# Half of the adjacency scatters moved beside the first convolution of a graph network, with hand-overs by four node tiles

## The edit

NOW goes from 3 to 2. The first 392 chunks of 128 edges, taken in order, are scattered in the message pass, two in each edge tile; the other 390 are scattered after the ends' gathers, in order, in batches of 8. A table made early (tile_ready) says for each node tile how many batches it needs, and conv 0 loads an adjacency tile once so many batches have landed; so conv 0 may run while the scatters go on. Conv 0 now multiplies the 49 source blocks of every node tile first, holds the result (in z_sb), then does the two joint jobs, and adds the joint rows' part in a second step, 6 matmuls to a node tile, from the joint blocks loaded once (links). The steps between projection, eviction, split and keeping, before conv 0 and between convs 0 and 1, are done for four node tiles at a time (PACK) with one instruction for the four; between convs 1, 2 and 3 they stay as they were. The hand-over from conv 0 to conv 1, before interleaved with conv 0's jobs, becomes a stage of its own.

```diff
 AK = PARTS * PARTS * EDGE_DIM
 SLOTS = 4
+PACK = 4
 REPEAT = 1024
-NOW = CH - 1
+NOW = 2
+BATCH = 8
 MATRICES = ["W0", "W_node", "W_src", "W_dst", "W_ef"]
 BIAS = {"W0": 0}
...
+    PACKS = math.ceil(NT / PACK)
     SCATTERS = math.ceil(n_edges / P)
+    EARLY = ET * NOW
+    LATE = CN - EARLY
+    BATCHES = math.ceil((SCATTERS - EARLY) / BATCH)
...
-            sp.wait_ge(adj_made, 16 * (SCATTERS + EXT))
             sp.wait_ge(node[-1]["kept"], NG)
-            for q in range(CONVS):
+
+            def fill_first(j, lane, nth):
+                if not (isinstance(j, int) and j < SLOTS):
+                    sp.wait_ge(conv["summed_up"], j - (SLOTS - 1))
+                batches = nc.values_load(tile_ready[0:1, bass.ds(j, 1)], engines=[mybir.EngineType.SP], min_val=1,
+                                         max_val=BATCHES + 1)
+                sp.wait_ge(adj_ready, batches)
+                sp.dma_start(slots[:, lane, 0:NT, :].rearrange("p b n -> p (b n)"),
+                             adj[bass.ds(j, 1), :, 0:NT * P].rearrange("a p c -> (a p) c")).then_inc(slot_landed[lane], 16)
+
+            over_first_jobs(fill_first, sp)
+
+            sp.wait_ge(adj_ready, BATCHES + 1)
+            for i in range(EXT):
+                sp.wait_ge(conv["summed_up"], NT - SLOTS + 1 + (i - NT) % SLOTS)
+                sp.dma_start(slots[:, i, 0:NT, :].rearrange("p b n -> p (b n)"), adj[NT + i, :, 0:NT * P])\
+                  .then_inc(slot_landed[i], 16)
+            sp.wait_ge(conv["summed_up"], NT - 1)
+            sp.dma_start(links, adj[0:NT, :, NT * P:KB * P].rearrange("t p (e n) -> p t e n", e=EXT)).then_inc(links_landed, 16)
...
-                    pool.wait_ge(last_redirected, 2)
-                    for c in range(NOW, SCATTERS, CH):
-                        pool.indirect_dma_start(
-                            out=adj_all, out_offset=bass.IndirectOffsetOnAxis(ap=cell[:, c:c + 1], axis=0),
-                            in_=copies_last[:, c // CH:c // CH + 1], in_offset=None).then_inc(adj_made, 16)
+                    pool.wait_ge(late_redirected, 2)
+
+                    def batch_done(i):
+                        begun = sum(min(BATCH, SCATTERS - EARLY - k * BATCH) for k in range(i % 2, i + 1, 2))
+                        pool.wait_ge(late_made[i % 2], 16 * begun)
+                        pool.sem_inc(adj_ready, 1)
+
+                    pool.wait_ge(adj_made, 16 * (EARLY + EXT))
+                    pool.sem_inc(adj_ready, 1)
+                    for i in range(BATCHES):
+                        for c in range(i * BATCH, min((i + 1) * BATCH, SCATTERS - EARLY)):
+                            pool.indirect_dma_start(
+                                out=adj_all, out_offset=bass.IndirectOffsetOnAxis(ap=cell_late[:, c:c + 1], axis=0),
+                                in_=copies_late[:, c:c + 1], in_offset=None).then_inc(late_made[i % 2], 16)
+                        if i:
+                            batch_done(i - 1)
+                    batch_done(BATCHES - 1)
...
+            def turn_pack(q, g, source_of):
+
+                wait(pe, conv["evicted"], two_packs_back(q * NT, g))
+                for k in pack_tiles(g):
+                    at = k % PACK * P
+                    last = nc.tensor.transpose(bank(2 + g % 2, F)[:, at:at + P], source_of(k), ident[:, :])
+                last.then_inc(conv["turned"], len(pack_tiles(g)))
+
+            def project_pack(q, g):
+
+                pe.wait_ge(conv["evicted"], pack_end(q * NT, g))
+
+                wait(pe, conv["split"], two_packs_back(q * NT, g))
+                wait(pe, conv["zkept"], two_packs_back(q * NT, g))
+                for k in pack_tiles(g):
+                    at = k % PACK * P
+                    last = nc.tensor.matmul(projected_pack(g % 2)[:, k % PACK, 0:2 * F], turned_pack[:, g % 2, at:at + P],
+                                            w_conv[q][:, :], start=True, stop=True)
+                last.then_inc(conv["projected"], len(pack_tiles(g)))
...
+            for g in range(PACKS + 1):
+                if g < PACKS:
+                    pe.wait_ge(node[-1]["kept"], (pack_end(0, g) - 1) // GT + 1)
+                    turn_pack(0, g, lambda k: x_sb[:, k, :])
+                if g:
+                    project_pack(0, g - 1)
+
+            y = parts_of_y[0]
+
+            def sum_up_first(j, lane, nth):
+                pe.wait_ge(slot_landed[lane], nth * 16 + 16)
+
+                wait(pe, conv["reduced"], j - 1)
+                for s in range(NT):
+                    if isinstance(j, int) and j == 0:
+                        wait_for_packs(0, s)
+                    last = nc.tensor.matmul(bank(lane % 2, P, PARTS_F), slots[:, lane, s, :],
+                                            y[:, s, :, :].rearrange("p c f -> p (c f)"), start=s == 0, stop=s == NT - 1)
+                last.then_inc(conv["summed_up"], 1)
+
+            over_first_jobs(sum_up_first, pe)
+
+            for i in range(EXT):
+                pe.wait_ge(slot_landed[i], 16 * uses_of_slot(i, 1))
+                pe.wait_ge(conv["reduced"], NT + i - 1)
+                for s in range(NT):
+                    last = nc.tensor.matmul(bank((NT + i) % 2, P, PARTS_F), slots[:, i, s, :],
+                                            y[:, s, :, :].rearrange("p c f -> p (c f)"), start=s == 0, stop=s == NT - 1)
+                last.then_inc(conv["summed_up"], 1)
+
+            pe.wait_ge(links_landed, 16)
+            pe.wait_ge(conv["extended"], EXT)
+
+            def link_pack(g):
+
+                wait(pe, conv["posted"], two_packs_back(0, g))
+                for k in pack_tiles(g):
+                    at = k % PACK * F
+                    for e in range(EXT):
+                        for c in range(PARTS):
+                            last = nc.tensor.matmul(bank(g % 2)[:, at:at + F], links[:, k, e, :], y[:, NT + e, c, :],
+                                                    start=e == 0 and c == 0, stop=e == EXT - 1 and c == PARTS - 1)
+                last.then_inc(linked, len(pack_tiles(g)))
+
+            for g in range(PACKS + 2):
+                if g < PACKS:
+                    link_pack(g)
+                if 1 <= g <= PACKS:
+                    pe.wait_ge(conv["posted"], pack_end(0, g - 1))
+                    turn_pack(1, g - 1, lambda k: pack_out[:, k // PACK % 2, k % PACK, :])
+                if g >= 2:
+                    project_pack(1, g - 2)
...
+            def evict_pack(q, g):
+
+                act.wait_ge(conv["turned"], pack_end(q * NT, g))
+
+                wait(act, conv["projected"], two_packs_back(q * NT, g))
+                n = len(pack_tiles(g))
+                nc.scalar.activation(turned_pack[0:F, g % 2, 0:n * P], bank(2 + g % 2, F, n * P),
+                                     ACT.Relu if q == 1 else ACT.Copy).then_inc(conv["evicted"], n)
+
+            def keep_z_pack(q, g):
+                act.wait_ge(conv["split"], pack_end(q * NT, g))
+                n = len(pack_tiles(g))
+                nc.scalar.activation(z_sb[:, g * PACK:g * PACK + n, :], projected_pack(g % 2)[:, 0:n, F:2 * F], ACT.Copy)\
+                  .then_inc(conv["zkept"], n)
+
+            def evict_and_keep_packs(q):
+                for g in range(PACKS):
+                    evict_pack(q, g)
+                    if g:
+                        keep_z_pack(q, g - 1)
+                keep_z_pack(q, PACKS - 1)
+
+            evict_and_keep_packs(0)
+            evict_and_keep_packs(1)
...
+            chain.do(v.tensor_scalar(tile_ready[:, :], bank(7, 1, NT), float(EARLY * P), float(BATCH * P - 1 - EARLY * P),
+                                     ALU.max, ALU.add))
+            chain.do(v.tensor_scalar(tile_ready[:, :], tile_ready[:, :], (BATCH * P).bit_length() - 1, None,
+                                     ALU.logical_shift_right))
...
-                    counted = copies[:, bass.ds(t * CH, NOW)]
+                    counted = copies[:, bass.ds(t * NOW, NOW)]
                     v.tensor_scalar(is_repeat[:, s, :], counted, float(REPEAT), None, ALU.is_ge)
-                    v.tensor_scalar(cell_ring[:, s, :], cell[:, bass.ds(t * CH, NOW)], 0, None, ALU.bitwise_or)\
+                    v.tensor_scalar(cell_ring[:, s, :], cell[:, bass.ds(t * NOW, NOW)], 0, None, ALU.bitwise_or)\
...
-                    last_of_tiles = lambda t: t.rearrange("p (t c) -> p t c", c=CH)[:, :, NOW]
-                    chain.do(v.tensor_scalar(is_last_repeat[:, :], last_of_tiles(copies), float(REPEAT), None, ALU.is_ge))
-                    v.tensor_scalar(copies_last[:, :], last_of_tiles(copies), float(REPEAT), None, ALU.min)\
-                     .then_inc(last_redirected, 1)
-                    v.copy_predicated(last_of_tiles(cell), is_last_repeat[:, :], elsewhere_last[:, :])\
-                     .then_inc(last_redirected, 1)
+                    for s in range(RING):
+                        dve.wait_ge(sums_stored[s], 16 * EI * (p + 1))
```

(114 more changed lines are left out.)

46 lines of the change are left out of this document (26 added, 20 removed).

## What the kernel has to compute

```python
dst = jnp.minimum((6250 * jax.random.uniform(key, (100000,)) ** 2.0).astype(jnp.int32), 49999)
_o = jnp.argsort(dst, stable=True)
...
def _sage_conv(x, src, dst, Wl, b, Wr, n_nodes):
    agg = jax.ops.segment_sum(x[src], dst, num_segments=n_nodes)
    cnt = jax.ops.segment_sum(jnp.ones((src.shape[0],), x.dtype), dst, num_segments=n_nodes)
    agg = agg / jnp.maximum(cnt, 1.0)[:, None]
    return agg @ Wl.T + b + x @ Wr.T
...
x = _layernorm(x + _L0_gnn_ref(x, src, dst, ...))             # pass SOFT
x = _layernorm(x + _L1_gnn_ref(x, edge_index, edge_attr, ...)) # pass MESSAGE
h = relu(_sage_conv(x, ...)); x = _layernorm(x + _sage_conv(h, ...))  # convs 0, 1
h = elu(_sage_conv(x, ...));  x = _layernorm(x + _sage_conv(h, ...))  # convs 2, 3
```

## Where the time went without the edit

| | before |
|---|---|
| time, median of three | 5589.87 us |
| profiled execution: time / span | 5581.76 / 5580.0 us |
| TensorE busy | 3214.1 us (58%) |
| VectorE busy | 2709.5 us (49%) |
| ScalarE busy | 1578.8 us (28%) |
| GpSimd busy | 2489.1 us (45%) |
| mean granted TensorE clock | 0.817 |
| DMA, mean over the span | 144 GB/s |

### One profiled run, no edit

How to read it: one execution, slowest core, us unless ns; L and a number is a source line. 1 busy time by engine, 2 the same in 40 slices (tenths; PEclk the granted TensorE clock), 3 DMA queues, 4 the chain that set the end, 5 groups by cost and what they waited for, 6 DMA issues and landing times.

```text
span 5580.0 us, 71606 instructions
## 1 busy us (share of the span) xinstructions
PE 3214.1 (58%) x18541; PEld 2357.2 (42%) x18541; DVE 2709.5 (49%) x6211; ACT 1578.8 (28%) x3821; POOL 2489.1 (45%) x2580
## 2 busy tenths in 40 slices
PE   0444444444464444444544444452118999999999
PEld 0333333333343333333333333332106887778777
DVE  3777777777644444444444444445312234433333
ACT  1666666666222222222222222221000001111000
POOL 6555555555555555565556555656760000000000
PEclk9999999999986666666666666665558999999999
DMA  6555555555223333333333333332014666666676
GB/s 201 167 179 171 176 180 179 175 177 163 63 73 87 93 87 91 88 86 87 87 88 86 88 87 86 94 90 52 3 37 170 249 251 249 243 250 252 253 276 231
DMA packets 411992, 801.65 MB, mean 144 GB/s; under 512 B 237480, under 2 KB 288396, under 8 KB 385692
## 3 DMA queue, kind: packets, MB, share of 16 engines
q1 hardware_dynamic: 263894, 591.99, 31.4%
q0 software_dynamic: 82320, 90.28, 7.3%
q10 hardware_dynamic: 65718, 118.62, 5.6%
HBM read 581.84 MB, written 218.74 MB: 143 GB/s over the span
## 4 chain that ended last, share of the span: by engine, by line
another core or an unknown queue 30%; PE 27%; issue 17%; ACT 12%; DVE 8%; ACTq 3%; POOL 2%; SPq 1%; DMA 0%; DVEq 0%; POOLq 0%
PE ps L991 22%; ACT ps L1040 2%; DVE second L1474 2%; ACT out_ring L1056 2%; ACT dump L1044 2%; ACT relu_dump L1040 2%; DVE area L1490 1%; PE ps L953 1%; ACT out_ring L1064 1%; ACT second L1081 1%; ACTq L1066 1%; ACT ps L1076 1%; DVE second L1484 1%; ACTq L1060 1%
## 5 line engine op out<-in xcount | busy, mean ns | idle before, releaser
L843 PE MATMUL ps<-ident,area 96*128 96x96 f32 x2352 | 440.4, 355 | 1151.5 <-issue 485.8
L693 POOL DMA_INDIRECT area<-src_table,idx_src x784 | 752.5, 960 | 532.0 <-DMA idx_src<-src_dram 277.3
L693 POOL DMA_INDIRECT area<-relu_table,idx_src x784 | 742.2, 947 | 537.0 <-issue 331.6
L843 PEld LDWEIGHTS ps<-ident,area 96*128 96x128 f32 x2352 | 351.0, 211 | 1274.9 <-issue 1015.1
L1461 DVE TENSOR_TENSOR_SCAN area<-flags,area,ps 96x512 f32<-96x512 int8 x196 | 249.8, 1275 | 1215.3 <-ACT dump L1044 995.4
L704 POOL DMA_INDIRECT adj<-copies_ring,cell_ring x587 | 579.4, 987 | 375.2 <-DVE cell_ring L1442 199.5
L991 PE MATMUL ps<-early,area 128*128 128x288 bf16 x5194 | 665.9, 287 | 1.6 <-DVE early L1606 1.6
L991 PE MATMUL ps<-second,area 128*128 128x288 bf16 x5194 | 651.2, 286 | 0.5 <-DVE second L1606 0.5
L991 PEld LDWEIGHTS ps<-early,area 128*128 128x128 f16 x5194 | 508.9, 98 | 129.8 <-issue 2.1
L991 PEld LDWEIGHTS ps<-second,area 128*128 128x128 f16 x5194 | 508.2, 98 | 128.1 <-DVE second L1606 1.1
L1426 DVE SCALAR_TENSOR_TENSOR second<-second,area,ps 128x512 bf16<-128x512 f32 x784 | 538.6, 743 | 0.0
(11 more groups left out here) (298 smaller groups left out, 4647.8 us busy)
## 6 DMA issues: line engine op xcount, KB each, us to landing
area<-adj SPq DMA_DIRECT2D x196, 1632.0 KB
adj<-early SPq DMA_DIRECT2D x102, 816.0 KB
soft_sums<-out_ring ACTq DMA_DIRECT2D x196, 384.0 KB
second<-key_dram SPq DMA_DIRECT2D x98, 512.0 KB
area<-dst_table SPq DMA_DIRECT2D x784, 48.0 KB
sums<-out_ring ACTq DMA_DIRECT2D x196, 192.0 KB
second<-caps_dram SPq DMA_DIRECT2D x98, 192.0 KB
attr<-attr_parts SPq DMA_DIRECT2D x196, 72.0 KB
```

Source lines behind the costliest of these rows:

```text
L693: pool.indirect_dma_start(out=src_rows[:, s, c, :], out_offset=None, in_=gather_table[p], in_offset=bass.IndirectOffsetOnAxis(ap=idx_src[s ...
L843: last = nc.tensor.transpose(ps[:, b, c * F:(c + 1) * F], r[:, (s * CH + c) * P:(s * CH + c + 1) * P], ident[0:F, 0:F])
```

## Forecast, written ahead of the run

GpSimd and the transfers behind it set the pace: the message pass gains 190 us, the part behind it stays level (631 us before, 601 plus 30 after), so 5590 - 190 = 5400 us, between 5320 and 5600 us.

## Timing with the edit

New time over old: 1.0069, so slower.

The changed kernel takes 5625.33 us (median; 5612.36 to 5637.69) where the kernel before takes 5588.09 us: 1.0069 times as long, 95% interval 1.0057 to 1.0082. The profiled execution has a span of 5619.1 us against 5580.0 us.

What follows compares the result with a forecast made beforehand.

Steps and rivals of the forecast that it cites:

- The message pass: In the message pass: 195 fewer scatters take off 250 us if the waits stay; counted as 190 us.
- gather latency: In the message pass: the gather latency, shown by the waits, may take over, so less than 250 us is saved.
- fit beside: Behind the pass: conv 0's 333 us of matmuls fit beside 511 us of scatters, after about 110 us of packs.
- The way to the other side: Behind the pass: scatters and conv 0 do not overlap, 942 us in place of 631, kernel near 5711 us; chance 0.18.
- delay per step: Before conv 0, beside the scatters: the projection packs take about 110 us.
- The scatters: Behind the pass: 390 scatters at 1.31 us each take 511 us.
- The end of the stage: Behind the last scatter: tile and joint jobs 20 us, load 15 us, 13 packs 4 us each, about 90 us.

## Afterwards

### Why the prediction was wrong

The forecast was 5400 us; measured were 5625 us where the kernel before takes 5588 us. The main cause of the measured outcome: behind the message pass GpSimd issues 390 scatters (indirect DMAs) without a pause, one every 1.33 us on the mean, and during that run TensorE gets through one instruction per 1.40 us, a weight load or a matmul. So of conv 0's 2401 matmuls 131 were recorded, and some 100 done (VectorE took up the second tile of 49 at 4218 us), when TensorE was set free at 4224 us, at the same point as in the kernel before (4227 us), and the 195 scatters that had left the message pass were paid in full behind it. With these scatters left out, the same conv 0 ran its 2401 matmuls in 296 us, and the kernel took 5070 us where the kernel before takes 5521 us. With nothing left out, and only a short memset behind each scatter that GpSimd waits for, so that they come every 1.56 us, the kernel took 5444.5 us, 0.976 times the kernel before (0.9743 to 0.9777) in place of 1.0069 times.

- The message pass was forecast to be 190 us shorter, and at most 250 us, since GpSimd's issue bounds it. It became 245 us shorter (2208 to 1963 us), and it was 242 us longer in the run in which the third scatter of each edge tile was put back into it than in one without. The mechanism was right; the 60 us held back for a gather latency that might take over were not needed, as the gathers' idle time stayed at 529 us (532 us before).
- The step that failed: that conv 0's 333 us of matmuls "fit beside" 511 us of scatters. The dependences gave them room, and what the scatters did to TensorE's pace took it away: 36 matmuls in 100 us beside the scatters, against 819 in 100 us when they were left out.
- The way to the other side was named, with a chance of 0.18: scatters that slow conv 0 so that nothing overlaps, 942 us in place of 631 us. Measured were 932 us in place of 652 us from the first late scatter to conv 1. So the rival's mechanism was the outcome, and its stage was within 10 us, in part by luck: the 511 us of scatters and the 90 us at the end were 36 and 15 us short, and the full 341 us of conv 0 behind them were 61 us too much. The kernel ended at 5625 us, not at the rival's 5711 us, because the pass gave 245 us and not 190 us, and because the stage had cost 652 us before. That is a loss of 0.7%, less than the rival's 2.2%.
- The trace of the kernel before already showed the pace: a node tile of the projection, 6 TensorE instructions, took 8.43 us beside the scatters and 2.94 us once TensorE was free. Counted per instruction, 6 x 1.40 us, it gives for the 4802 instructions of conv 0 (2401 weight loads and as many matmuls) an estimate of 6700 us at that pace, so that they cannot overlap 511 us of scatters. The forecast took it as a delay per step, about 110 us for 13 packs of four node tiles. In fact a pack of 24 instructions took 33.6 us at that pace; the first four ran before the hold set in, and from the first pack's projection to the end of the last pack it was 258 us.
- The scatters were put at 1.31 us each, 511 us. Their issue took 519 us, and TensorE stayed held for another 28 us.
- The end of the stage was put at 90 us. From conv 0's last tile to conv 1 it takes 105 us (23 us for the two joint jobs and their loads, 81 us for 13 packs, 6.3 us each and not 4 us), and with spaced scatters the last tile ends 36 us after the last scatter, so 140 us. The hand-over from conv 0 to conv 1, which had run inside conv 0's jobs, became a stage of its own: from the start of conv 0's free run to conv 1 the changed kernel takes 43 us more (385 and 342 us), although part of conv 0 was already done.

What stays open is why TensorE is held. It is not that the scatters' transfers pile up: GpSimd's 390 scatters make 12,480 packets, those of each scatter mostly begin 1.6 us after its issue, from the first to the last, and the last packet begins at 4197.8 us, while TensorE is held until 4224 us. The Trainium skill (DMA: Bandwidth & Descriptors, SWDGE vs HWDGE vs iDMA) says that GpSimd writes its descriptors into rings in SBUF, which the DMA engines drain, and that one such queue is allocated; this trace shows no such ring falling behind. Something else that each scatter leaves behind is worked off every 1.40 us. The traces have one lead: each scatter raises its semaphore 16 times, and of these 16 steps they hold 1.8 on the mean while TensorE is held (3720 to 4190 us), 2.8 with the unwaited small memset (3660 to 4160 us), and 14.3 with the waited memset (3900 to 4290 us). So the recording of events may itself be what is overrun and what holds TensorE. In the message pass the share recorded is as low (1.4 of 16 for a gather), and no run looked for a hold there. Every execution timed here has its span and granted clock on record, so each was traced, and no run took the recording apart from the chip: whether an untraced execution is held is not shown.

### What to carry to other kernels

Work that is moved "beside" a long run of another engine's DMAs has to be checked for more than its dependences: look in the old trace at how the engine that is to work there fares during that run, per instruction and not per step, and price the new work with that. If GpSimd must issue many indirect DMAs beside TensorE, try them a little further apart: here a wait for a 0.22 us memset behind each one turned a loss of 0.7% into a gain of 2.4%, in traced executions, and a wait for a longer one (0.54 us) gave most of it back. When work that is taken out of a bound stage comes back elsewhere with its full time, it is not hidden, only relocated.

### What the runs showed of the hardware that was not expected

| spacing of the DMAs behind the message pass, mean us | matmuls of TensorE in 100 us beside them | run |
|---|---|---|
| 1.33 | 36 | 390 writes of 128 two-byte cells, changed kernel |
| 1.33 | 36 | 390 reads of the same cells |
| 1.41 | 64 to 101 | with a memset of 128x1 |
| 1.56 | 689 at first, then 284 to 422, bound by the batches | with a wait for a memset of 128x128 |
| 1.89 | 727 at first, then 209 to 340, bound by the batches | with a wait for a memset of 128x512 |

In the changed kernel an indirect DMA of 128 cells was issued every 1.28 us for the first 250 or so and every 1.40 us towards the end, in step with TensorE, while the DMA engines showed a busy share of 0.02. What slows the issue there is not shown. VectorE's own work was not slowed: its five instructions of a pack of four node tiles, each waiting for the one before, took 2.6 us. TensorE's granted clock was 0.50 (1.2 GHz) while it was held with hardly any work, 0.85 in the 100 us in which it was freed, and 1.00 (2.4 GHz) in the next 100 us; a matmul of 0.40 us filled little of the 2.80 us between two. The same seems to happen with gathers and in a shorter run: in the kernel before, 49 gathers of 768 bytes per row behind the soft pass (1409 to 1474 us, most of them 1.25 us apart) end while VectorE and ScalarE wait for TensorE, for 28 and 31 us, until 1479 us, 5 us after the last of them.

```profile
1448.28 3.30 PE L901 MATMUL ps<-m_W,second 97*128 97x96 f32 x14 [8.58 <-issue]
...
1472.51 0.95 POOL L740 DMA_INDIRECT area<-soft_sums,end_row  x1 [0.31 <-issue]
...
1478.98 0.86 DVE L1569 TENSOR_TENSOR second<-ps,x_sb 128x672 f32<-128x672 f32 x1 [27.62 <-remote]
1479.00 0.91 ACT L1132 ACTIVATE second<-ps 96x896 f32<-96x896 f32 x1 [30.78 <-remote]
```

That these waits are the same hold is read from this trace alone; no run took them apart.
